# Loading each 1 MB chunk of the adjacency matrix in four column quarters

**Profile.** One profiled execution on the slowest core, in us unless ns is written; L12 is line 12 of the kernel. 1 busy time (PEld: TensorE's weight loads), 2 busy tenths in 40 slices (PEclk: granted clock), 3 DMA queues, 4 the chain that ended last, 5 costly groups with the idle time before them and its releaser, 6 DMA issues.

```text
span 1790.0 us, 27772 instructions
## 1 busy us (share of the span) xinstructions
PE 1502.0 (84%) x8602; PEld 1242.0 (69%) x8602; DVE 1289.7 (72%) x1825; ACT 1231.7 (69%) x3027; POOL 550.5 (31%) x499
## 2 busy tenths in 40 slices
PE   3243456788898889999998999999999999996797
PEld 2133355677677778778886788888888888883586
DVE  4555567778787787887877878777876776865554
ACT  3555577788788778777884777777777777765153
POOL 1000011122222222222222455555555554544011
PEclk9866778999999999999999999999999999997699
DMA  8999999999998888777786777777777777743173
GB/s 270 356 331 332 361 313 350 336 339 343 315 320 284 280 273 276 240 236 230 218 261 183 209 224 223 223 227 215 217 219 226 221 226 213 219 145 118 54 231 122
DMA packets 235480, 446.55 MB, mean 249 GB/s; under 512 B 9545, under 2 KB 27081, under 8 KB 235361
## 3 DMA queue, kind: packets, MB, share of 16 engines
q1 hardware_dynamic: 229328, 426.18, 75.7%
q0 software_dynamic: 6032, 18.90, 2.8%
HBM read 424.07 MB, written 20.97 MB: 249 GB/s over the span
## 4 chain that ended last, share of the span: by engine, by line
PE 58%; DVE 14%; DMA 12%; ACT 9%; issue 5%; POOL 2%; SPq 0%; ACTq 0%; DVEq 0%; POOLq 0%
PE turned L569 20%; DMA a_ring<-in_adj 12%; PE acc L584 10%; PE acc L586 9%; PE acc L585 9%; DVE lo L1019 5%; ACT xns L859 4%; ACT hi L845 3%; PE bank_b L708 2%; DVE part L1023 2%; DVE lnx L1123 1%; PE bank_c L702 1%; ACT s_hi L851 1%; PE bank_c L701 1%; PE bank_c L700 1%
## 5 line engine op out<-in xcount | busy, mean ns | idle before, releaser
L1019 DVE TENSOR_TENSOR lo<-turned,hi 128x1024 fp32r<-128x1024 f32 x544 | 658.7, 1222 | 316.9 <-ACT hi L845 315.7
L569 PE MATMUL turned<-ident,a_ring 128*128 128x128 f32 x4352 | 589.3, 280 | 224.9 <-DMA a_ring<-in_adj 178.7
L569 PEld LDWEIGHTS turned<-ident,a_ring 128*128 128x128 f32 x4352 | 520.2, 144 | 331.4 <-DMA a_ring<-in_adj 160.4
L845 ACT ACTIVATE hi<-turned 128x1024 fp32r<-128x1024 f32 x544 | 548.9, 1018 | 238.9 <-PE turned L569 238.5
L1409 POOL TENSOR_TENSOR s_lo<-sup,s_hi 128x512 fp32r<-128x512 f32 x256 | 331.1, 1294 | 988.3 <-ACT s_hi L851 988.3
L584 PE MATMUL acc<-hi,s_hi 128*128 128x512 f32 x1024 | 455.1, 444 | 2.9 <-issue 2.0
L586 PE MATMUL acc<-hi,s_lo 128*128 128x512 f32 x1024 | 412.0, 402 | 0.0
L585 PE MATMUL acc<-lo,s_hi 128*128 128x512 f32 x1024 | 410.9, 401 | 0.0
L859 ACT ACTIVATE xns<-a_ring 128x512 bf16<-128x512 f32 x512 | 316.8, 622 | 77.9 <-DMA a_ring<-in_adj 70.7
L1023 DVE TENSOR_REDUCE part<-a_ring 128x2 f32<-128x1024 f32 (+1 forms) x256 | 304.1, 1212 | 65.1 <-DMA a_ring<-in_adj 65.0
L586 PEld LDWEIGHTS acc<-hi,s_lo 128*128 128x128 f32 x1024 | 197.8, 193 | 45.2
(11 more groups left out here) (221 smaller groups left out, 935.4 us busy)
## 6 DMA issues: line engine op xcount, KB each, us to landing
a_ring<-in_adj SPq DMA_DIRECT2D x376, 1024.0 KB, 6.0
a_ring<-sw_dram SPq DMA_DIRECT2D x16, 1024.0 KB, 5.7
sw_dram<-sw POOLq DMA_DIRECT2D x55, 256.0 KB, 5.5
x_in<-in_x SPq DMA_DIRECT2D x32, 256.0 KB, 7.1
out_x<-expd POOLq DMA_DIRECT2D x16, 256.0 KB, 2.9
sw<-in_L_ffn_hy_in_w SPq DMA_DIRECT2D x9, 256.0 KB, 8.0
sw_dram<-sw SPq DMA_DIRECT2D x9, 256.0 KB, 2.0
sw<-in_L_ffn_hy_out_w SPq DMA_DIRECT2D x4, 256.0 KB, 8.6
```

Of the source, the lines that this page charges most:

```text
L569: ins = pe.transpose(turned[h][:, at:at + P], a_ring[:, n % RING, t, col:col + P], ident[:, :])
L845: act.activation(hi[:, 2 * (m % 2) + h, :], turned[h][:, :], ACT.Copy).then_inc(hi_done, 1)
L1019: dve.tensor_tensor(lo[:, slot, :], turned[h][:, :], hi[:, slot, :], ALU.subtract).then_inc(lo_done, 1)
```

**Timings so far.**

| | before |
|---|---|
| time, median of 2 runs | 1788.56 us |
| span of the profiled execution | 1790.0 us |
| PE busy | 1502.0 us (84%) |
| DVE busy | 1289.7 us (72%) |
| ACT busy | 1231.7 us (69%) |
| POOL busy | 550.5 us (31%) |
| DMA packets, bytes | 235480, 446.55 MB |
| HBM read, written | 424.07 MB, 20.97 MB |
| hardware DMA queue, share of 16 engines' span | 75.7% |

**Computes.**

```python
# x: (8192, 128), adj: (8192, 8192), float32
def _L0_gnn_ref(x, adj, W):
    A_hat = adj + jnp.eye(adj.shape[0], dtype=adj.dtype)
    d_inv_sqrt = jnp.sum(A_hat, axis=1) ** (-0.5)
    A_norm = d_inv_sqrt[:, None] * A_hat * d_inv_sqrt[None, :]
    support = x @ W.T
    return jax.nn.relu(A_norm @ support)

x = x + _L0_gnn_ref(_layernorm(x), adj, L0_gnn_W)
# the feed-forward block: softmax weights sw of each row over 8 heads x 64 slices,
# slice tokens = sw^T @ fx, a small sequence mixer on the 64 tokens,
# then out = sw @ tokens @ out_w.T + out_b
x = x + _L0_ffn_ref(_layernorm(x)[None], ...)[0]
return x
```

**Modification.** The load of a chunk, one transfer over all partitions with four runs of 2048 bytes in each, becomes four transfers, each over all partitions with 128 of the 512 columns: four runs of 512 bytes in each partition. The bytes, their places in SBUF and the order of chunks are the same. The four transfers raise the same semaphore by 16 each, so every wait for a chunk is for 64 in place of 16: nobody starts on a part of a chunk. The loads of `sw_dram` at the end are cut in the same way.

```diff
             def load(n, slot, K, J):
-                sp.dma_start(a_ring[:, slot], a_rows[K][:, :, bass.ds(J * CH, CH)]).then_inc(a_in[slot], 16)
+                for q in range(4):
+                    sp.dma_start(a_ring[:, slot, :, q * P:(q + 1) * P], a_rows[K][:, :, bass.ds(J * CH + q * P, P)])\
+                        .then_inc(a_in[slot], 16)
...
                 for r, n, m in LAST_BLOCKS[:RING]:
                     sp.wait_ge(t_done, lin(2 * (m - RING + 1), 2 * RING, g))
-                    sp.dma_start(a_ring[:, n % RING], sw_rows[r + RING * g]).then_inc(a_in[n % RING], 16)
+                    for q in range(4):
+                        sp.dma_start(a_ring[:, n % RING, :, q * P:(q + 1) * P],
+                                     sw_rows[r + RING * g][:, :, q * P:(q + 1) * P]).then_inc(a_in[n % RING], 16)
...
                 if h == 0:
-                    pe.wait_ge(a_in[n % RING], lin(16 * (n // RING + 1), 16, g))
+                    pe.wait_ge(a_in[n % RING], lin(64 * (n // RING + 1), 64, g))
...
             def row_sums(c, g=0):
-                act.wait_ge(a_in[c.n % RING], lin(16 * (c.n // RING + 1), 16, g))
+                act.wait_ge(a_in[c.n % RING], lin(64 * (c.n // RING + 1), 64, g))
...
             def row_sums(c, g=0):
-                dve.wait_ge(a_in[c.n % RING], lin(16 * (c.n // RING + 1), 16, g))
+                dve.wait_ge(a_in[c.n % RING], lin(64 * (c.n // RING + 1), 64, g))
```

**Predicted.** The prediction took the DMA stream of chunks to bound the kernel up to 450 us, partly to 650 us, hardly later. Terms of 113, 15 and 7 us made 135 us more: 1924 us, between 1850 and 2040 us with 80%.

**After the run.** Slower: a run takes 4.5% more time than it did.

The changed kernel takes 1869.26 us (median of 2 runs, 1868.05 and 1870.46), 80.7 us more than the 1788.56 us before: ratio 1.0446, 95% interval 1.0408 to 1.0484. Its profiled execution has a span of 1868.8 us. The bytes are the same, the packets are not.

What follows compares the result with a forecast made beforehand.

Steps and rivals of the forecast that it cites:

- The price of a small packet: In the DMA engines: 27 ns for each 512-byte packet, four costing 108 ns in place of 84, a chunk 3.5 us, not 2.7.
- The way to no slowdown: Small packets alone pass at nearly 21 ns, the same bytes per second; time stays about 1795 us; chance of within 2%: 0.11.
- the term of 113 us for the stretch up to 450 us: Up to 450 us, where the chunk stream sets the pace: about 141 chunks, each 0.8 us longer, add 113 us.
- The terms for the rest: After 450 us: 15 us to 650 us for uneven demand, 7 us for the rest of the first reading and last loads.
- the second reading hides its transfers: In the second reading a chunk comes every 4.9 us, so the longer transfers are hidden.
- The issues: Four issues of a chunk, 0.37 to 0.50 us each, take at most 2.0 us, less than the transfer.

**Why the prediction was right in its direction and too high by 54 us.**

The forecast was 1924 us (1850 to 2040), slower by 135 us; measured were 1869.26 us against 1788.56 us, slower by 80.7 us.

**The main cause.** Cutting a partition's run from 2048 to 512 bytes makes four packets of each one, and every packet costs time beside its bytes. In a kernel that does nothing but load chunks, they pass at 387 GB/s with runs of 2048 bytes and at 290 GB/s with runs of 512, or 2.71 and 3.62 us for each 1 MB chunk. While the first reading streams the matrix, that new ceiling lies below what the kernel used to draw. Four transfers to a chunk with the runs left at 2048 bytes took 1784.93 us against 1789.16 us for the kernel before, measured beside it, so neither the issues nor the semaphores cost anything.

**The price of a small packet: right.** It was read from one microsecond in which a small tensor with 512-byte runs passed beside chunks, 27 ns each, against 84 ns for 2048 bytes, and a chunk of 3.5 us was forecast. The changed stream showed a chunk every 3.6 us; 28 and 85 ns were measured with loads alone, 3.62 us against 2.71. The difference at full flow, 0.91 us a chunk, is even a little more than the 0.8 us that the forecast took. The way to no slowdown, that the small packets' price was only that of mixing, did not occur: alone they cost the same. The Trainium skill, on the page "DMA: Bandwidth & Descriptors", names 512 bytes as the smallest transfer for line rate (section "Specifications"); the measurement differs, 290 against 387 GB/s. Its section "Why small descriptors are slow (HBM only)" gives about 3 cycles to each packet beside 32 bytes a cycle (and 32 bytes of descriptor, left out here); with the 850 MHz of "Where 436 GB/s comes from" an estimate by that page is 22 ns for 512 bytes and 79 ns for 2048, 13% more for a chunk. The runs show 33% more, so the direction agrees and the price for each packet here is higher, about 9.4 ns by the line through four sizes (85, 47, 28 and 19 ns for 2048, 1024, 512 and 256 bytes).

**The step that failed: the term of 113 us for the stretch up to 450 us.** It took 0.8 us for each of 141 chunks, the difference of the prices at full flow. But the kernel before did not run at full flow. It drew 340 GB/s on average between 45 and 450 us, 3.1 us a chunk, and 389 only in its busy stretches. The DMA share of 0.98 to 0.99 was read as a full queue. In the same trace it reads 1.05 where chunks flow without a gap (window; engines' busy time and count; granted clock, DMA share, GB/s):

```profile
148.00:160.00 12.00, 0.00 (x0) 0.00 (x0) 5.91 (x5) 6.36 (x19) 0.00 (x0) 0.50 1.05 391
```

With 512-byte runs it reads 1.16 over 45 to 450 us. The DMA view of 130 to 160 us, GB/s in 40 slices of 0.75 us, before:

```profile
GB/s 232 279 330 347 300 314 377 393 339 300 355 380 303 221 292 388 322 268 265 268 322 358 360 371 410 418 396 410 385 388 390 390 391 380 388 380 391 391 390 366
```

and with 512-byte runs in every load:

```profile
GB/s 292 292 291 292 283 293 290 291 293 280 295 294 292 292 290 291 290 290 290 290 292 284 303 286 284 299 295 288 292 290 289 292 290 291 289 292 290 290 292 287
```

Before, flow at 390 alternates with dips to 221 to 300; after, there are no dips. SyncE's waits for a free buffer fit this (45 to 450 us; total, times, longest). Before:

```profile
SPq L516 <- DVE part L1023: 217.0, 90, 8.2
```

and after, of the same kind:

```profile
SPq L518 <- DVE part L1027: 2.1, 2, 1.5
```

Before, SyncE waited for the compute engines to free a buffer; after, a buffer is almost always free when SyncE comes to it. These waits don't measure the dips, as SyncE also waited 8.3 of the 12 us from 148 to 160 us, with the flow at 391 GB/s.

So a slower stream first fills the room of 12% that lay between 340 and 387 GB/s. The sum with the rates of the whole stretch: 175 us at 344 and 230 us at 337 GB/s are 137.7 MB; at 289 GB/s they take 476 us in place of 405, 71 us more. With the first 45 us (271 against 239 GB/s, about 5 us) that is 76 us in place of 113.

**The terms for the rest: also too high.** Some 22 us were set for what follows 450 us. From 450 to 650 us the kernel before drew 299 GB/s, the changed one 291: 59.8 MB take 5.5 us more. 76 and 5.5 us make 81.5, and 80.7 were measured, so next to nothing is left for the later chunks. VectorE's row sums, one for each of the 256 chunks of the first reading, show where the delay arose (stretch from the start, VectorE's busy time in row sums and their count, granted clock, DMA share, GB/s). Before:

```profile
0.00:448.00 448.00, 158.84 (x135) 0.83 0.97 333
0.00:646.00 646.00, 222.38 (x188) 0.87 0.95 323
0.00:943.00 943.00, 303.56 (x256) 0.91 0.90 298
```

and with 512-byte runs in every load:

```profile
0.00:520.00 520.00, 160.02 (x135) 0.80 1.15 285
0.00:725.00 725.00, 223.17 (x188) 0.85 1.13 286
0.00:1022.00 1022.00, 305.45 (x256) 0.89 1.07 275
```

The 135th row sum comes 72 us later (to some 3 us), the 188th 79 us and the last 79 us later: the loss is complete well before the first reading ends. That the second reading hides its transfers was right: with small packets there and in the last loads alone the kernel took 1783.01 us, against 1789.16 us before and 1784.93 us with 2048-byte runs in every load; from 950 to 1250 us it is paced by TensorE, busy 295 of 300 us at 216 GB/s.

**The issues: right, though the trace after looked otherwise.** They were said to take less than the transfers. In the changed stream each issue lasts 0.88 us and SyncE's sequencer holds 18% of the chain that ended last, but loads issued from two engines passed at the same 290 GB/s with issues of 1.8 us each. The issuer spends most of an issue waiting for the DMA engines behind it.

**What to carry to other kernels.**

Price a layout change of a transfer by its packets: on these loads a packet cost about 9.4 ns and 37.6 ns for each 1024 bytes, so the same bytes in runs of 512 in place of 2048 took a third longer, while four transfers in place of one, with the runs left long, cost nothing. Charge a slower stream against the rate that the stage really draws over its whole length, not against the peak rate of a busy microsecond: where the new ceiling lies below that average, the stage takes its bytes at the ceiling's rate (289 for 340 GB/s here), and a stage that draws much less than the ceiling (216 of 290 GB/s) loses nothing. A ceiling just above the average is not free: with runs of 1024 bytes, which pass at 348 GB/s alone, the stage drew 334 in place of 340 GB/s and the kernel took 1802.56 us, 13.4 us more. From 130 to 160 us its flow was held near 350 GB/s in the busy stretches, where the kernel before reached 390, and still had dips, down to 89; that this accounts for the 13.4 us was not tried. A long issue, or a chain that runs through an issuing engine, can be the mark of a full queue behind it.

**What the runs showed that was not expected.**

Four transfers of 256 KB in place of one of 1 MB, with 2048-byte runs, were a little faster than one: 1784.93 us, ratio 0.9976 (0.9963 to 0.9989), and 1783.01 us, ratio 0.9973 (0.9957 to 0.9990), where only the first reading was cut so and the later loads had 512-byte runs. The first stretch drew 352 in place of 344 GB/s. Loads alone showed no such gain, 387 GB/s both ways, so it comes from how the loads meet the rest of the kernel. The cause was not tried and stays open, as does what makes the dips in the flow before.

A DMA share above 1 is common where packets are small: 1.14 to 1.18 in the changed kernel, 1.29 with 256-byte runs in the loads alone. It can't be compared between kernels with different packets; the GB/s row can.
